# A graph attention kernel: an indirect gather moved ahead of an indirect scatter, and eight extra matmuls per tile

## The chip, the cores and the metric

The kernel runs on one core of a Trainium2 chip. The metric is the device time of one execution in microseconds (us), lower is better. Times of the kernel before are the median of three runs; rows are from one profiled execution.

## The reference, cut to what matters

One layer of graph attention over 100,000 nodes with 256 features and 8 heads, 25,000 edges sorted by destination, plus a self edge per node:

```python
h = relu(layernorm(x))
xp = (h @ W).reshape(n, H, HD)
e = leaky_relu(a_src[src] + a_dst[dst])        # src, dst: edges, then self edges
m = segment_max(e, dst)
ex = exp(e - m[dst])
alpha = ex / (segment_sum(ex, dst)[dst] + 1e-16)
msg = segment_sum(alpha[:, :, None] * xp[src], dst)
r = msg.reshape(n, D) + bias + h
out = x + (relu(layernorm(r) * ln_g + ln_b) @ W1 + b1 ... relu ...) @ W2 + b2
```

The part that matters here is the running softmax over the edges: several edges can have the same destination, in one tile or in neighbouring tiles.

## The kernel before, in words

The program has three stages in order. The first, about 0 to 945 us, goes over 196 chunks of 512 nodes: layer norm, three-part fp32r matmuls with W, and two row tables in device memory, `xp_rows` (features and scores) and `state_rows` (per node: 256 weighted features, 8 sums, 8 maxima, started from the self edge). The third, from about 2297 us, goes over the chunks again and does the two-layer network.

The second stage, with which the change has to do, goes over the edges in 196 tiles of 128 (partition p holds edges p*196 to p*196+195, so one tile holds one edge per partition, and neighbours in a tile's column order are far apart in the list, while a partition's neighbours in time are near). For each tile:

- GpSimd issues four indirect DMAs, in the order of its `step` at line 636: the scatter of the tile's new rows into `state_rows` (L646), the gather of the old rows of a later tile into `old` (L658), and the gathers of source features `xg` (L669) and destination scores `ag` (L670) of a tile far ahead. Every fourth step has a copy of four index columns (L632), and every fourth another (L687); each is 0.20 us long in the trace. In GpSimd's step s the scatter is of tile s-13, the gather of old rows of tile s-11, and `xg`, `ag` are of tile s.
- TensorE, in its `step` at line 734, works on tile c = s-12: one matmul sums the weights of equal destinations (L744, into bank `pS`), two link the state of the two tiles before (L749, L750, `pS`), and three make the row link in bank `pF`: identity times `old` (L754), and the new rows of the two tiles before through masks (L756, L759). L754 waits for the gather; L759 waits for the new rows of tile c-1. Then come four matmuls of 512 columns for the maxima (L772, L773, `pG`), in every fourth step four transposes of scores (L780), and the message sum of tile c (L787, `pV`).
- VectorE, in its `step` at line 794: the state of tile c from `old` and `pS` (L804, waits for the gather and for L750), two small operations (L813, L815), then the new row of tile c-1 (L821, releases the scatter L646), small operations up to the weight (L833 to L843), the weighted features (L847), the kept row (L849, waits for the row link), a reduction over `pG` (L855) and in every fourth step four score operations (L862 to L870), for which the transposes L780 wait. Such a step is called the fourth step below.
- ScalarE makes the masks (L717 to L721) two tiles ahead, and two small pieces of the state (L701, L703).

A gather of tile n must not read a row that the scatter of tile n-3 or an earlier one has yet to write; rows of tiles n-2 and n-1 come over the links. That is what its waits in the code say:

```python
if o.after(3):
    pool.wait_ge(stored, 16 * (o.n - 2))
```

The waits of the scatter are these; `new_made` is what L821 counts:

```python
pool.wait_ge(new_made, e.n + 1)
pool.wait_ge(state, STATE * e.n + 5)
if e.after(1):
    pool.wait_ge(stored, 16 * e.n)
```

Each engine's instructions run in order, and its waits hold back all that follows on it.

Of the kernel before, what the change touches and what calls it, by code (L numbers as in the profile page):

```python
# [5 lines left out]
P = 128  # L6
# [49 lines left out]
def gat_kernel(nc, x, src, dst, w, att_src, att_dst, bias, ln_g, ln_b, w1, b1, w2, b2, out):  # L56
# [21 lines left out]
    state_rows = nc.dram_tensor("state_rows", [NS, DS], F32, kind="Internal").ap()  # L78
    mask_rows = nc.dram_tensor("mask_rows", [P, C * 3 * P], BF16, kind="Internal").ap()

    with ExitStack() as whole:
# [12 lines left out]
        def own_wait(eng):  # L94


            eng.sem_inc(passed[eng])
# [10 lines left out]
        identb = sb("identb", [P, P], BF16)  # L108
# [437 lines left out]
        with ExitStack() as st:  # L546
            taken_x = sb("taken_x", [P, 8, 2], I32, st)
            taken_r = sb("taken_r", [P, 16, 2], I32, st)
# [79 lines left out]
            @block.gpsimd  # L628
            def _(pool):
                def take_x(s):  # L630
                    k = s.slot(8)
                    pool.tensor_copy(taken_x[:, k:k + 4], x_index[:, bass.ds(s.n, 4)]).then_inc(x_taken, 4)  # L632

                take_x(Place(0, 0, True, False))

                def step(at):
                    ahead, g, t, o, e = at(-1), at(0), at(10), at(11), at(13)
                    if e.live:
                        k = e.slot(4)

                        pool.wait_ge(new_made, e.n + 1)
                        pool.wait_ge(state, STATE * e.n + 5)
                        if e.after(1):
                            pool.wait_ge(stored, 16 * e.n)
                        own_wait(pool)
                        pool.indirect_dma_start(state_rows, bass.IndirectOffsetOnAxis(taken_r[:, e.slot(16), 1:2], 0), new[:, k], None).then_inc(stored, 16)  # L646
                    if o.live:
                        k = o.slot(4)
                        if o.after(3):

                            pool.wait_ge(stored, 16 * (o.n - 2))
                        if o.after(4):

                            pool.wait_ge(row_linked, o.n - 3)
                            pool.wait_ge(state, STATE * (o.n - 4) + 1)
                        pool.wait_ge(r_taken, (o.n - k) + 4)
                        own_wait(pool)
                        pool.indirect_dma_start(old[:, k], None, state_rows, bass.IndirectOffsetOnAxis(taken_r[:, o.slot(16), 0:1], 0)).then_inc(old_landed[k], 16)  # L658
                    if g.live:
                        k = g.slot(4)  # L660
                        pool.wait_ge(x_taken, (g.n - k) + 4)
                        if g.after(8):

                            pool.wait_ge(scored, SCORE * (g.n - k - 4))
                        if g.after(16):

                            pool.wait_ge(weighed_ready, g.n - 15)
                        own_wait(pool)
                        pool.indirect_dma_start(xg[:, g.slot(16)], None, xp_rows, bass.IndirectOffsetOnAxis(taken_x[:, g.slot(8), 0:1], 0)).then_inc(x_landed[g.slot(8)], 16)  # L669
                        pool.indirect_dma_start(ag[:, g.slot(16)], None, xp_rows, bass.IndirectOffsetOnAxis(taken_x[:, g.slot(8), 1:2], 0),  # L670
                                                element_offset=H).then_inc(x_landed[g.slot(8)], 16)
                    if ahead.slot(4) == 0 and (ahead.looped or 0 < ahead.n < C):
                        if ahead.after(8):

                            k = ahead.slot(8)
                            for i in range(4):
                                pool.wait_ge(x_landed[k + i], 4 * (ahead.n - 8 - k) + 32)
                            own_wait(pool)
                        take_x(ahead)
                    if t.live and t.slot(4) == 0:  # L680
                        k = t.slot(16)
                        if t.after(16):
                            for i in range(4):
                                pool.wait_ge(old_landed[i], 4 * (t.n - 12))
                            pool.wait_ge(stored, 16 * (t.n - 12))
                            own_wait(pool)
                        pool.tensor_copy(taken_r[:, k:k + 4], row_index[:, bass.ds(t.n, 4)]).then_inc(r_taken, 4)  # L687
                pipeline(pool, step, C, DEPTH, 16)
                pool.wait_ge(stored, 16 * C)

# [41 lines left out]
            @block.tensor  # L732
            def _(pe):
                def step(at):
                    c, u = at(12), at(5)
                    if c.live:
                        j, k = c.slot(2), c.slot(4)
                        k1, k2 = (k + 3) % 4, (k + 2) % 4
                        pe.wait_ge(masks_ready, 3 * c.n + 1)
                        pe.wait_ge(we_ready, (c.n - k) + 4)  # L740
                        if c.after(1):
                            pe.wait_ge(state, STATE * (c.n - 1) + 1)
                            pe.wait_ge(ws_copied, c.n)
                        nc.tensor.matmul(pS[:, A2:A2 + H], m32[:, k, 0], we[:, c.slot(16)], start=True, stop=True).then_inc(ws_summed, 1)  # L744
                        if c.after(1):

                            pe.wait_ge(state, STATE * (c.n - 1) + 5)
                            if c.after(2):
                                nc.tensor.matmul(pS[:, 0:A2], m32[:, k, 2], new[:, k2, D:DS], start=True, stop=False)  # L749
                            nc.tensor.matmul(pS[:, 0:A2], m32[:, k, 1], new[:, k1, D:DS], start=not c.after(2), stop=True).then_inc(state_linked, 1)  # L750
                        if c.after(1):
                            pe.wait_ge(kept_made, c.n)
                        pe.wait_ge(old_landed[k], 4 * (c.n - k) + 16)
                        ins = nc.tensor.matmul(pF[:, 0:D], ident[:], old[:, k, 0:D], start=True, stop=not c.after(1))  # L754
                        if c.after(2):
                            nc.tensor.matmul(pF[:, 0:D], m32[:, k, 2], new[:, k2, 0:D], start=False, stop=False)  # L756
                        if c.after(1):
                            pe.wait_ge(new_made, c.n)
                            ins = nc.tensor.matmul(pF[:, 0:D], m32[:, k, 1], new[:, k1, 0:D], start=False, stop=True)  # L759
                        ins.then_inc(row_linked, 1)  # L760
                    for i in range(4):
                        q = at(6 + i)
                        if q.live and q.slot(4) == 0:

                            k = q.slot(16) // 4 % 2
                            pe.wait_ge(apart_ready, q.n + 4)
                            pe.wait_ge(sT_ready, q.n + 4)
                            if q.after(4) or i > 1:
                                pe.wait_ge(largest, q.n + i - 1)
                            for h in range(2):  # L770
                                whole_bank = pG[i % 2][:, h].rearrange("p t n -> p (t n)")
                                nc.tensor.matmul(whole_bank, identb[:], apart[:, k], start=True, stop=False)  # L772
                                ins = nc.tensor.matmul(whole_bank, pick[:, 2 * i + h], sT[:, k], start=False, stop=True)  # L773
                            ins.then_inc(spread_out, 1)
                    if u.live and u.slot(4) == 0:
                        pe.wait_ge(scored, SCORE * (u.n + 4))
                        if u.after(4):
                            pe.wait_ge(sT_ready, u.n)
                        for t in range(4):
                            ins = nc.tensor.transpose(pE[0:A2, t * P:(t + 1) * P], score_parts[:, t].bitcast(F32), ident[:])  # L780
                        ins.then_inc(s_turned, 4)
                    if c.live:
                        j, k = c.slot(2), c.slot(4)
                        pe.wait_ge(weighed_ready, c.n + 1)
                        if c.after(1):
                            pe.wait_ge(new_made, c.n)
                        nc.tensor.matmul(pV[:, 0:D], m32[:, k, 0], weighed[:, j], start=True, stop=True).then_inc(summed, 1)  # L787
                pipeline(pe, step, C, DEPTH, 16)

            @block.vector  # L790
# [333 lines left out]
```

## Time and profile before

| | |
|---|---|
| median of three runs | 3699.02 us (3696.59 to 3701.26) |
| the profiled execution: its time, its span | 3698.67 us, 3696.8 us |
| busy share of the span: TensorE, VectorE, ScalarE, GpSimd | 88%, 72%, 62%, 66% |
| first gather of old rows to last (L658) | 977.2 to 2276.8 us |

Shares over the whole span mix three stages with different limits: TensorE is almost always busy in the first and third, and waits in the second. The second stage is read by itself below. A matmul in fp32 is shown as two records ("x2"), one after the other; some records of L772 are missing from the trace, which is why fewer are counted than there are.

### The profile page before, as it was taken

To read this page: it belongs to the slowest core of one execution; us is meant where nothing else is said; L and a number is where in the kernel's file an instruction comes from. 1 tells how busy PE (TensorE), PEld (TensorE's weight loads), DVE (VectorE), ACT (ScalarE), POOL (GpSimd) and SP (SyncE) were. 2 spreads that over 40 slices of the span, in tenths; PEclk is the share of its full clock that TensorE was granted. 3 is DMA by queue.
4 is the path that set the end of the run, shared out by engine and by line. 5 is a ranking of instruction groups with operands and counts; after the bars stand their busy time and mean duration, and the time that the engine had idled before them with its cause. 6 is when DMAs were issued, how large, how long until landed. Compare 5 with 4: busy or idle time off the path is not lost. (4 is left out here: it accounts for less than half of the span.)

```text
span 3696.8 us, 82948 instructions
## 1 busy us (share of the span) xinstructions
PE 3239.9 (88%) x20502; PEld 2807.3 (76%) x20572; DVE 2644.8 (72%) x8373; ACT 2301.4 (62%) x5441; POOL 2455.7 (66%) x2667
## 2 busy tenths in 40 slices
PE   6999999999577777777777775799999999999999
PEld 6999999999354555555555453699999999999998
DVE  7888888888455555555555554877777777777776
ACT  6999999999222222222222222888888888888885
POOL 3555555555565555655555553988888888888884
PEclk9999999999788777788787876899999999999999
DMA  6999999999422222222222222666666666666663
GB/s 237 378 379 379 379 380 379 380 378 372 138 78 82 73 77 78 77 81 76 78 76 77 80 73 80 218 229 230 225 230 227 226 231 224 227 229 224 229 230 115
DMA packets 295864, 754.02 MB, mean 204 GB/s; under 512 B 36791, under 2 KB 138805, under 8 KB 295733
## 3 DMA queue, kind: packets, MB, share of 16 engines
q1 hardware_dynamic: 261236, 669.95, 50.6%
q0 software_dynamic: 34496, 82.74, 7.9%
q14 instruction: 101, 0.82, 0.1%
q8 instruction: 31, 0.51, 0.1%
HBM read 384.59 MB, written 367.97 MB: 204 GB/s over the span
## 5 line engine op out<-in xcount | busy, mean ns | idle before, releaser
L525 PE MATMUL p<-wx,hT 128*128 128x272 f32 x4704 | 712.5, 293 | 0.0
L525 PEld LDWEIGHTS p<-wx,hT 128*128 128x128 f32 x4704 | 635.5, 189 | 0.0
L1097 PE MATMUL p<-nT,w1p 128*128 128x512 f32 x2352 | 610.6, 395 | 6.9 <-DVE uT L961 6.9
L1085 PE MATMUL p<-w2p,uT 128*128 128x256 f32 x4704 | 598.0, 283 | 0.9 <-DVE y L991 0.9
L1085 PEld LDWEIGHTS p<-w2p,uT 128*128 128x128 f32 x4704 | 563.2, 189 | 1.2 <-issue 1.1
L1014 POOL TENSOR_TENSOR r<-hs_,msg 128x1024 f32<-128x1024 f32 x196 | 472.0, 2408 | 94.6 <-issue 58.4
L1097 PEld LDWEIGHTS p<-nT,w1p 128*128 128x128 f32 x2352 | 429.2, 188 | 92.9 <-issue 7.1
L701 ACT ACTIVATE stt<-pS 128x8 f32<-128x8 f32 x196 | 34.7, 177 | 727.8 <-DVE stt L804 720.4
L459 POOL TENSOR_TENSOR norm<-ven,half 128x4 f32<-128x4 f32 x196 | 203.3, 1037 | 416.5 <-issue 374.6
L1017 POOL TENSOR_TENSOR xb<-xs_,b2b 128x1024 f32<-128x1024 f32 x196 | 469.9, 2398 | 0.0
L646 POOL DMA_INDIRECT state_rows<-new,taken_r x196 | 198.0, 1010 | 366.6 <-DVE weight L843 201.3
L961 DVE SCALAR_TENSOR_TENSOR uT<-p,uT 128x512 fp32r<-128x512 f32 x392 | 270.9, 692 | 234.3 <-ACT uT L1044 233.7
L1060 ACT ACTIVATE hs_<-xs_,norm_ 128x256 f32<-128x256 f32 x784 | 406.8, 603 | 27.2 <-DMA xs_<-in_x 22.8
L499 ACT ACTIVATE hs<-xs,norm 128x256 f32<-128x256 f32 x784 | 405.8, 595 | 14.1 <-DVE norm L388 14.1
L1035 ACT ACTIVATE rn<-r,nmn,rsn 128x256 f32<-128x256 f32 x784 | 406.6, 595 | 11.0 <-DVE nmn L983 10.8
L754 PE MATMUL pF<-old,ident 128*128 128x256 f32 x392 | 169.3, 521 | 251.8 <-DMA old<-state_rows,taken_r 251.1
L804 DVE TENSOR_TENSOR stt<-old,pS 128x16 f32<-128x16 f32 x195 | 33.4, 171 | 444.5 <-DMA old<-state_rows,taken_r 310.7
L1044 ACT ACTIVATE uT<-p 128x512 fp32r<-128x512 f32 x392 | 231.8, 592 | 191.8 <-PE p L1099 191.8
L991 DVE TENSOR_TENSOR y<-p,xb 128x512 f32<-128x512 f32 x392 | 269.1, 687 | 48.5 <-PE p L1085 48.5
L381 DVE TENSOR_TENSOR hT<-pt,hT 128x512 fp32r<-128x512 f32 x392 | 251.5, 684 | 58.6 <-ACT hT L492 58.5
L953 DVE BATCH_NORM_STATS2 sta_<-r 128x6 f32<-128x256 f32 x784 | 273.6, 411 | 25.4 <-POOL r L1014 25.4
L773 PE MATMUL pG<-sT,pick 128*128 128x512 f32 x392 | 275.7, 762 | 1.3 <-ACT apart L729 1.3
(147 smaller groups left out, 7054.5 us busy)
## 6 DMA issues: line engine op xcount, KB each, us to landing
xp_rows<-ev SPq DMA_DIRECT2D x196, 544.0 KB, 4.4
state_rows<-es SPq DMA_DIRECT2D x196, 544.0 KB, 5.5
xs<-in_x SPq DMA_DIRECT2D x196, 512.0 KB, 6.2
xs_<-in_x SPq DMA_DIRECT2D x196, 512.0 KB, 3.3
msg<-state_rows SPq DMA_DIRECT2D x196, 512.0 KB, 5.5
out<-y SPq DMA_DIRECT2D x196, 512.0 KB, 4.4
mask_rows<-mk SPq DMA_DIRECT2D x49, 384.0 KB, 2.9
mks<-mask_rows SPq DMA_DIRECT2D x49, 384.0 KB, 3.4
```

What stands on the lines that cost most here:

```text
L499: ins = nc.scalar.activation(hs[:, j, q], xs[:, k, q], ACT.Relu, bias=norm[:, j, 1, q:q + 1], scale=norm[:, j, 0, q:q + 1])
L525: nc.tensor.matmul(p1[:, q, 0:DX], hT[d][:, j, c, q * P:(q + 1) * P], wx[e][:, c], start=(n == 0 and c == 0), stop=False)
L773: ins = nc.tensor.matmul(whole_bank, pick[:, 2 * i + h], sT[:, k], start=False, stop=True)
L953: ins = nc.vector.bn_stats(sta[:, j, q], r[:, k, q])
L961: nc.vector.scalar_tensor_tensor(uT[1][:, j, c], p2[:, c], 0.0, uT[0][:, j, c].bitcast(F32), ALU.max, ALU.subtract).then_inc(uT_low, 1)
L991: nc.vector.tensor_tensor(y[:, j, 2 * c:2 * c + 2], p3[:, c].rearrange("p (q n) -> p q n", q=2), xb[:, k, 2 * c:2 * c + 2], ALU.add).then_ ...
L1014: pool.tensor_tensor(r[:, k], hs[:, a.slot(2)], msg[:, k], ALU.add).then_inc(r_made, 1)
L1017: pool.tensor_tensor(xb[:, a.slot(8)], xs[:, k], b2b[:].rearrange("p (a n) -> p a n", a=1).broadcast_to([P, Q, D]), ALU.add).then_inc(xb_m ...
L1035: ins = nc.scalar.activation(rn[:, j, q], r[:, k, q], ACT.Identity, bias=nmn[:, k, q:q + 1], scale=rsn[:, k, q:q + 1])
L1060: ins = nc.scalar.activation(hs[:, j, q], xs[:, k, q], ACT.Relu, bias=norm[:, k, 1, q:q + 1], scale=norm[:, k, 0, q:q + 1])
L1085: ins = nc.tensor.matmul(p3[:, q // 2, (q % 2) * D:(q % 2 + 1) * D], uT[d][:, j, c, q * P:(q + 1) * P], w2p[e][:, c], start=(n == 0 and c ...
L1097: nc.tensor.matmul(p2[:, o_], w1p[e][:, c, o_ * P:(o_ + 1) * P], nT[d][:, j, c], start=(n == 0 and c == 0), stop=False)
```

## The change

On GpSimd the block that gathers the old rows of tile s-11 comes first in the step, ahead of the scatter of tile s-13; its waits are the same. On TensorE, between the state link (L750) with the wait for `kept_made` and the wait for the gathered rows, eight matmuls of bf16 identity by 512 columns are issued, into the bank `pF`, which the next matmul (L754, `start=True`) begins anew. Nothing reads them.

```diff
 def step(at):   # gpsimd
     ahead, g, t, o, e = at(-1), at(0), at(10), at(11), at(13)
+    if o.live:
+        k = o.slot(4)
+        if o.after(3):
+            pool.wait_ge(stored, 16 * (o.n - 2))
+        if o.after(4):
+            pool.wait_ge(row_linked, o.n - 3)
+            pool.wait_ge(state, STATE * (o.n - 4) + 1)
+        pool.wait_ge(r_taken, (o.n - k) + 4)
+        own_wait(pool)
+        pool.indirect_dma_start(old[:, k], None, state_rows, ...).then_inc(old_landed[k], 16)
     if e.live:
         ...
         pool.indirect_dma_start(state_rows, ..., new[:, k], None).then_inc(stored, 16)
-    if o.live:
-        ... (the same block)
     if g.live:
 
 # tensor, step of tile c
     if c.after(1):
         pe.wait_ge(kept_made, c.n)
+    for _ in range(8):
+        nc.tensor.matmul(pF[:].rearrange("p (t n) -> p t n", t=4), identb[:],
+                         identb[:].rearrange("p (t n) -> p t n", t=1).broadcast_to([P, 4, P]), start=True, stop=True)
     pe.wait_ge(old_landed[k], 4 * (c.n - k) + 16)
     ins = nc.tensor.matmul(pF[:, 0:D], ident[:], old[:, k, 0:D], start=True, stop=not c.after(1))
```

## Rows read from the trace of the kernel before

**Rows 1.** Busy us by stretch: PE, PEld, DVE, ACT, POOL; granted clock, DMA share, GB/s.

```profile
0.00:940.00 940.00, 903.09 (x7844) 898.50 (x7844) 799.91 (x2833) 829.57 (x1964) 471.21 (x805) 1.00 0.96 363
977.20:2284.80 1307.60, 963.34 (x3609) 673.24 (x3678) 739.58 (x2583) 292.37 (x1116) 756.20 (x856) 0.80 0.27 76
```

**Rows 2.** Gather L658: min/median/max ns, first and last start; its landing.

```profile
L658 POOL DMA_INDIRECT old<-state_rows,taken_r x196: 964/974/988, 977.2 to 2276.8; - x196
...
DMA to landing us min/median/max: 2.8/2.8/3.9
```

**Rows 3.** Waits, 1400 to 2000: us in total, times, longest.

```profile
DVE stt L804 <- DMA old<-state_rows,taken_r: 145.8, 65, 3.7
...
DVE stt L804 <- PE pS L750: 60.7, 24, 3.1
```

**Rows 4.** Timeline, 1615 to 1622: start, duration, [idle before, releaser].

```profile
1615.59 1.00 POOL L646 DMA_INDIRECT state_rows<-new,taken_r  x1 [1.29 <-DVE weight L843]
...
1616.89 0.97 POOL L658 DMA_INDIRECT old<-state_rows,taken_r  x1 [0.31 <-issue]
...
1619.42 0.94 POOL L670 DMA_INDIRECT ag<-xp_rows,taken_x  x1 [0.30 <-issue]
...
1619.74 0.17 DVE L804 TENSOR_TENSOR stt<-old,pS 128x16 f32<-128x16 f32 x1 [2.23 <-DMA old<-state_rows,taken_r]
...
1620.40 0.41 DVE L821 TENSOR_TENSOR new<-kept,pV 128x256 f32<-128x256 f32 x1
...
1621.85 1.00 POOL L646 DMA_INDIRECT state_rows<-new,taken_r  x1 [1.28 <-DVE gain L839]
```

**Rows 5.** Timeline of TensorE at full clock, a step that didn't wait for the gather.

```profile
1658.90 0.67 PE L754 MATMUL pF<-old,ident 128*128 128x256 f32 x2
...
1660.14 0.70 PE L759 MATMUL pF<-new,m 128*128 128x256 f32 x2
1660.67 0.38 PE L772 MATMUL pG<-apart,identb 128*128 128x512 bf16 x1
...
1661.12 0.39 PE L772 MATMUL pG<-apart,identb 128*128 128x512 bf16 x1
...
1661.59 0.69 PE L787 MATMUL pV<-weighed,m 128*128 128x256 f32 x2
...
1662.47 0.37 PE L750 MATMUL pS<-new,m 128*128 128x16 f32 x2
```

**Rows 6.** Timeline of TensorE: L754 to L759 with no wait between.

```profile
1678.14 0.67 PE L754 MATMUL pF<-old,ident 128*128 128x256 f32 x2 [2.47 <-DMA old<-state_rows,taken_r]
...
1679.15 0.70 PE L759 MATMUL pF<-new,m 128*128 128x256 f32 x2
```

**Rows 7.** Timeline of a fourth step, VectorE and TensorE.

```profile
1652.20 0.17 DVE L804 TENSOR_TENSOR stt<-old,pS 128x16 f32<-128x16 f32 x1 [2.15 <-DMA old<-state_rows,taken_r]
...
1653.62 1.06 PE L759 MATMUL pF<-new,m 128*128 128x256 f32 x2
...
1657.29 0.60 PE L780 MATMUL pE<-ident,score_parts 128*16 128x128 f32 x4 [0.88 <-DVE score_parts L870]
...
1658.53 0.38 PE L750 MATMUL pS<-new,m 128*128 128x16 f32 x2
...
1659.01 0.17 DVE L804 TENSOR_TENSOR stt<-old,pS 128x16 f32<-128x16 f32 x1 [1.78 <-PE pS L750]
```

**Rows 8.** Timeline of TensorE: one whole pass from L787 to L787.

```profile
1683.49 0.96 PE L787 MATMUL pV<-weighed,m 128*128 128x256 f32 x2
...
1689.82 0.63 PE L787 MATMUL pV<-weighed,m 128*128 128x256 f32 x1
```

**Rows 9.** Busy time and granted clock of two short stretches.

```profile
1646.10:1649.40 3.30, 3.30 (x9) 2.02 (x8) 2.82 (x11) 1.04 (x4) 1.49 (x4) 0.50 0.08 20
...
1683.60:1690.40 6.80, 6.80 (x20) 5.10 (x20) 3.70 (x12) 2.28 (x7) 1.96 (x3) 0.50 0.16 51
```

**Rows 10.** Timeline of TensorE: the wait ahead of a slow stretch.

```profile
1645.70 0.92 PE L754 MATMUL pF<-old,ident 128*128 128x256 f32 x2 [2.12 <-DMA old<-state_rows,taken_r]
```

More of the change, by code:

```diff
@@ L637, in step @@
                     ahead, g, t, o, e = at(-1), at(0), at(10), at(11), at(13)
[L638 to L646, printed above, removed]
                     if o.live:
@@ L658, in step @@
                         pool.indirect_dma_start(old[:, k], None, state_rows, bass.IndirectOffsetOnAxis(taken_r[:, o.slot(16), 0:1], 0)).then_inc(old_landed[k], 16)
+                    if e.live:
+                        k = e.slot(4)
+                        pool.wait_ge(new_made, e.n + 1)
+                        pool.wait_ge(state, STATE * e.n + 5)
+                        if e.after(1):
+                            pool.wait_ge(stored, 16 * e.n)
+                        own_wait(pool)
+                        pool.indirect_dma_start(state_rows, bass.IndirectOffsetOnAxis(taken_r[:, e.slot(16), 1:2], 0), new[:, k], None).then_inc(stored, 16)
                     if g.live:
@@ L752, in step @@
                             pe.wait_ge(kept_made, c.n)
+                        for _ in range(8):
+                            nc.tensor.matmul(pF[:].rearrange("p (t n) -> p t n", t=4), identb[:], identb[:].rearrange("p (t n) -> p t n", t=1).broadcast_to([P, 4, P]), start=True, stop=True)
                         pe.wait_ge(old_landed[k], 4 * (c.n - k) + 16)
```

## The prediction, on record before the changed kernel ran

> **What bounds the kernel now.** I read the busy time by stretch first [rows 1]. From 0 to 940 us TensorE is busy 903 of 940 us at a granted clock of 1.00. Between the first and the last gather of old rows it is busy 963 of 1307.6 us and the clock is 0.80 on average. The reader is to see there that no engine fills this second stage: the sum has to be made from one tile's chain. The change touches nothing outside this stage.
>
> The first and last start of the gather L658 give the stage's pace: (2276.8 - 977.2) / 195 = 6.66 us per tile [rows 2]. The waits [rows 3] tell who comes last: VectorE's L804, with which a tile's state begins, waited 65 times for the gathered rows and 24 times for TensorE's state link, of 89 tiles in that stretch. So the gather is last in about three steps of four.
>
> The timeline shows the loop [rows 4]. From the scatter to the gather behind it 1616.89 - 1615.59 = 1.30; from the gather to L804 1619.74 - 1616.89 = 2.85; from L804 to the end of L821, 1620.81 - 1619.74 = 1.07; from there to the next scatter 1621.85 - 1620.81 = 1.04. The sum is 6.26 us. The gather of a tile stands behind the scatter of two tiles before, and that scatter waits for L821, which stands behind the previous L804. The gather needs none of this for its data; it is the order that makes the loop.
>
> The fourth step has a longer chain [rows 7]: L804 to L804 takes 1659.01 - 1652.20 = 6.81, because the message sum waits for the transposes, these for L870, that for VectorE's reduction and in the end for the row link. Three steps of 6.26 and one of 6.81 make 6.40 on average; the rest to 6.66, 0.26 us, is TensorE at its lower clock, where a pass takes 6.33 us [rows 8], under a granted clock of 0.50 [rows 9].
>
> **The gather first.** GpSimd issues the same four transfers and the two copies per step; nothing is added. The gather is moved past the scatter alone, on one queue; SP's queue isn't touched. Behind the gather, and held back if it waits, are the scatter, `xg` and `ag`. Its wait is for the scatter of three tiles before, issued one step earlier with `xg` and `ag` in between: by the spacings of rows 4 (1.30, and 2.53 for the two gathers up to L670's start, then 0.94 + 0.30) the gather would start 1.30 + 1.26 + 1.24 = 3.80 us after that scatter. A transfer of its kind lands 2.8 us after issue [rows 2], so I take the wait as passed and cost it at nothing; the cover is the two source gathers. If it weren't passed, an instruction that was held shows 1.04 instead of 0.30 us before it starts, 0.74 us more.
>
> Is the gather then early enough? Count from L804 of tile n-2. The scatter of n-3 starts 1.07 + 1.04 = 2.11 later, the gather of n 3.80 behind it, at 5.91, and is in place at 5.91 + 2.85 = 8.76. Tile n's L804 would come two steps later, at about 11 us. It has 2.2 us to spare, so the gather is no longer last. GpSimd alone would need 3.83 + 0.94 + 0.30 + 0.10 (a copy of 0.20 us every second step) = 5.17 us per tile.
>
> **What is late next.** TensorE. A pass that didn't wait, at full clock: L754 to L759 1.01 [rows 6], L759 to L772 0.53, the four matmuls of 512 columns to L787 0.92, from L787 to the end of L750 1.25 [rows 5], sum 3.71. L754 followed L750's end at once there (1658.53 + 0.38 against 1658.90, [rows 5, 7]).
>
> **The eight matmuls.** They stand between L750 and L754, where TensorE now waits for the gather; without that wait nothing hides them, on any engine. The trace has no row of eight equal matmuls. The nearest is the pitch of L772: 0.45 us for two matmuls of 512 columns with their weight loads, 0.225 each [rows 5]. From below, 512 columns at 2.4 GHz are 0.213. From above, a record of one is 0.39 long [rows 5], which would hold if nothing overlapped. I take 0.22, near the pitch, so 8 x 0.22 = 1.76. An ordinary step is then 3.71 + 1.76 = 5.47, over GpSimd's 5.17.
>
> VectorE has to keep up: its L849 waits for the row link, 1.76 + 1.01 + 0.70 = 3.47 after the state link, and with L849 and the reduction L855 (0.42 and 1.22) it is done 5.1 after it. That is under 5.47 in an ordinary step.
>
> In the fourth step it isn't hidden. From the end of L759 (1653.62 + 1.06 = 1654.68) to the end of L750 (1658.91) go 4.23 us [rows 7], through L849, L870 and L780. With the matmuls ahead the step is 1.76 + 1.01 + 0.70 + 4.23 = 7.70: longer than 6.81, since the row link now ends later than L847 does. Four tiles: 3 x 5.47 + 7.70 = 24.11, that is 6.03 us per tile at full clock.
>
> **The clock.** At half clock a pass takes 6.33 instead of 3.71 us [rows 8, 9], and the eight matmuls twice 1.76, together 9.85 against 5.47: a microsecond at half clock does 0.555 of one at full clock and loses 0.445. Before, waits of TensorE absorbed much of it; now all counts. What precedes a fall is a wait: L754 waited 2.12 us at 1645.70 [rows 10] and from 1646.1 the clock is 0.50 [rows 9]. After the change ordinary steps have no wait, and the fourth has one, between the four matmuls for the maxima and L780: 1657.29 - 1654.68 = 2.61, less 0.53 + 0.92 - 0.70 = 0.75 of work, 1.86 us. It is shorter than the 2.12, comes once in four tiles and stands between full work. Where TensorE is always busy the clock is 1.00 [rows 1]. I take a granted clock of 0.98 in the stage, 4% of the time at half: 6.03 x (1 + 0.04 x 0.445) = 6.14.
>
> **The sum.** (6.66 - 6.14) x 195 = 101 us less. The profiled execution took 3698.67 us for a span of 3696.8, 0.3 us from the median of 3699.02; so 3598 us.
>
> The first stage shows that full-size loads lie beside matmuls: loads were busy 898 and matmuls 903 of the same 940 us [rows 1]. The Trainium skill (TensorE: Matmul & The Clock Gate, Part 3, "The mechanism") says otherwise, and its rule speaks against this change: a weight load overlaps running matmuls only where its row group differs, which never holds for full-size loads. By that page's load time of columns / 1.2, 107 ns for 128, and its 215.7 ns per matmul of 512 columns, the eight would be an estimated 2.58 us, and the sum 3598 + 0.82 x 195 = 3758 instead of 3598. The trace disagrees with the rule, and I go by the trace; rival 2 below prices it from rows.
>
> **The rivals.**
>
> (1) The clock, on the slower side. If each fourth step's wait brings a slow stretch of 6.8 us as in rows 9, four tiles lose 6.8 x 0.445 = 3.03: (24.11 + 3.03) / 4 = 6.79, +25 us, 3724. It decides from 4 x 0.63 / 0.445 = 5.7 us at half clock per four tiles, a granted clock of 0.89 in the stage. If it stays at 0.80, 24.11 / (1 - 0.4 x 0.445) / 4 = 7.33, 3830. For it speaks that a wait remains; against it that the wait is shorter and rarer. Chance 0.12.
>
> (2) The eight overlap with nothing, their weight loads neither. At the whole record of 0.39 they take 3.12, four tiles 24.11 + 5.44 = 29.55, 7.39 each, 3841. Rows 1 and the pitch of 0.45 speak against it. Chance 0.03.
>
> (3) GpSimd becomes the bound: the gather is held by `stored`, and 0.74 us are added, 5.17 + 0.74 = 5.91, with the scatter's own wait as well 6.2 or so. 6.25 us per tile give 3619. The 3.80 against 2.8 speaks against it. Chance 0.08.
>
> (4) The reorder doesn't advance the gather, for a wait in the chain that I don't see. Then the loop of 6.26 stays, the matmuls fill TensorE's wait, the fourth step is 7.70: 26.48 / 4 = 6.62, -8 us, 3691. Nothing in rows 4 speaks for it. Chance 0.03.
>
> **How the numbers follow.** My forecast, 3598, has 0.74. Its own range is 3565 (full clock and 0.213 per matmul: 5.41 and 7.64 make 5.97, -135) to 3640 (a granted clock of 0.94, or some steps late). Rival 3 lies inside. To leave out no more than 2 in 10 the range goes from 3562 up to 3680, which takes in a part of the clock's rival with slow stretches behind half of the fourth steps (6.41, 3650). No change that this kernel's measurement can tell is within 0.2%, 7.4 us. Faster 0.83 (forecast, rival 3, part of 4), same 0.03, slower 0.14 (rivals 1 and 2).
>
> **What would show it.** In the profile after: 195 gathers L658 at about 6.1 us pace; waits of L754 and L804 for the gathered rows near zero, L804 waiting for L750 instead; eight records at a pitch of 0.22 ahead of L754; steps of 5.5, 5.5, 5.5 and 7.7; one wait of L780 of 1.9 us; a granted clock over 0.95. It is wrong if the clock is below 0.89, if the eight have a pitch of 0.3 or more, or if GpSimd has a wait of its own ahead of the gather. The first and third stages stay as they are.

## The result and the profile after

The changed kernel takes 3510.19 us (3505.59 to 3516.42, four runs) against 3700.14 us (3696.59 to 3704.02) of the kernel before on the same chip: 0.9488 of its time, 95% interval 0.9468 to 0.9507. That is 190 us less, where 101 were forecast, and below the range of 3562 to 3680. The direction was right, the size was not.

By stretch, after (columns as in [rows 1]); the first line is the untouched first stage, the second the stage of the change:

```profile
0.00:940.00 940.00, 902.97 (x7844) 898.35 (x7844) 799.47 (x2831) 829.75 (x1964) 471.87 (x805) 1.00 0.96 363
977.20:2100.00 1122.80, 1033.47 (x5151) 693.51 (x5244) 746.58 (x2583) 292.55 (x1116) 758.53 (x855) 0.97 0.31 89
```

The first stage is as it was. TensorE is now busy 92% of the second, at a granted clock of 0.97 instead of 0.80. The gathers of old rows, now at L649, and the waits of 1400 to 2000 us, which answer to [rows 2] and [rows 3]:

```profile
L649 POOL DMA_INDIRECT old<-state_rows,taken_r x196: 943/969/1211, 977.7 to 2093.7; - x196
```

```profile
...
DVE stt L806 <- PE pS L750: 72.7, 86, 2.0
PEld pE L782 <- DVE score_parts L872: 56.7, 26, 2.7
DVE kept L851 <- PE pF L761: 52.7, 86, 2.1
PE pE L782 <- DVE score_parts L872: 45.8, 26, 2.3
...
POOL state_rows L658 <- DVE gain L841: 39.9, 34, 1.7
...
POOL old L649 <- DVE new L837: 12.6, 20, 0.8
...
DVE stt L806 <- DMA old<-state_rows,taken_r: 7.3, 6, 2.0
...
POOL old L649 <- DMA state_rows<-new,taken_r: 2.8, 3, 1.0
```

(From here on line numbers of the changed kernel are two higher behind the new matmuls: the state L804 is L806, the row link L754, L756, L759 is L756, L758, L761, the transposes L780 are L782.) The pace is (2093.7 - 977.7) / 195 = 5.72 us per tile, from 6.66: 0.94 x 195 = 183 us, which is the whole difference of the two spans (3696.8 - 3514.6 = 182.2). The state waits for the gather 6 times instead of 65, and 86 times for TensorE: the gather is no longer last.

A fourth step and the ordinary step behind it in the timeline of TensorE, start and duration, with one row of its weight loads (PEld), against [rows 5 to 7]:

```profile
1606.39 1.89 PE L754 MATMUL pF<-identb 128*128 128x512 bf16 x8
...
1612.81 0.60 PE L782 MATMUL pE<-ident,score_parts 128*16 128x128 f32 x4 [2.30 <-DVE score_parts L872]
...
1614.16 1.50 PEld L754 LDWEIGHTS pF<-identb 128*128 128x128 bf16 x8
1614.28 1.89 PE L754 MATMUL pF<-identb 128*128 128x512 bf16 x8
1616.00 0.59 PE L756 MATMUL pF<-old,ident 128*128 128x256 f32 x2
1616.43 0.59 PE L758 MATMUL pF<-new,m 128*128 128x256 f32 x2
1616.86 0.59 PE L761 MATMUL pF<-new,m 128*128 128x256 f32 x2
1617.29 0.38 PE L774 MATMUL pG<-apart,identb 128*128 128x512 bf16 x1
...
1618.21 0.59 PE L789 MATMUL pV<-weighed,m 128*128 128x256 f32 x2
...
1619.01 0.37 PE L750 MATMUL pS<-new,m 128*128 128x16 f32 x2
1619.23 1.89 PE L754 MATMUL pF<-identb 128*128 128x512 bf16 x8
```

The eight matmuls take 1616.00 - 1614.28 = 1.72 us, 0.215 each, with their weight loads (PEld) beside them. The ordinary step is 1619.23 - 1614.28 = 4.95 us, where 5.47 were forecast; the pass without the eight is 4.95 - 1.72 = 3.23, where 3.71 were forecast. The reader is to see where the 0.52 are: from L756 to L761 0.86 (forecast 1.01), from there to L774 0.43 (0.53), from L774 to L789 0.92 (0.92), from L789 to the next first matmul 1.02 (1.25), and 0.04 in the eight. Counted from 1000 to 2050 us, the ordinary steps average 5.02 us and the fourth 7.96; the 28 fourth steps wholly at full clock take 7.29 (forecast 7.70).

### The profile page after: what moved, and what is told of

It reads as the page before. It is cut to its first block and busy times, and to the rows that moved or that the text cites. A ratio compares the mean times of both kernels' runs of the same rounds, so it can differ in the third digit from the quotient of the medians.

```text
span 3514.6 us, 85903 instructions
## 1 busy us (share of the span) xinstructions
PE 3311.2 (94%) x22044; PEld 2828.0 (80%) x22140; DVE 2650.5 (75%) x8373; ACT 2301.8 (65%) x5441; POOL 2461.6 (70%) x2667
## 5 line engine op out<-in xcount | busy, mean ns | idle before, releaser
L754 PE MATMUL pF<-identb 128*128 128x512 bf16 x1568 | 398.7, 400 | 0.0
L658 POOL DMA_INDIRECT state_rows<-new,taken_r x196 | 195.1, 995 | 142.3 <-DVE gain L841 70.5
L754 PEld LDWEIGHTS pF<-identb 128*128 128x128 bf16 x1568 | 161.5, 112 | 155.6 <-issue 28.7
L364 DVE BATCH_NORM_STATS2 sta<-xs 128x6 f32<-128x256 f32 x784 | 273.8, 412 | 3.5 <-DMA xs<-in_x 3.5
```

Source lines behind the costliest of these rows:

```text
L364: ins = nc.vector.bn_stats(sta[:, j, q], xs[:, k, q])
L754: nc.tensor.matmul(pF[:].rearrange("p (t n) -> p t n", t=4), identb[:], identb[:].rearrange("p (t n) -> p t n", t=1).broadcast_to([P, 4, P ...
```

## The experiments

All start from the changed kernel, and all but one have the gather first. Pace is the first to the last gather of old rows over 195, clock is that of 980 to 2050 us, and pitch is the most frequent distance of the first two matmuls of the row link (L754 and L756 of before) at full clock; 0.51 and 0.52 are one value, read to 0.01.

| kernel | time, us | ratio to before, 95% interval | pace | clock | pitch |
|---|---|---|---|---|---|
| changed kernel | 3510.19 | 0.9488 (0.9468 to 0.9507) | 5.72 | 0.97 | 0.43 |
| gather_first_only | 3482.22 | 0.9395 (0.9379 to 0.941) | 5.56 | 0.87 | 0.51 |
| eight_only | 3705.24 | 1.0 (0.9987 to 1.0013) | 6.71 | 0.91 | 0.43, 0.54 |
| two | 3485.05 | 0.9408 (0.9384 to 0.9432) | 5.56 | 0.90 | 0.43, 0.54 |
| four | 3486.88 | 0.9409 (0.9393 to 0.9425) | 5.59 | 0.91 | 0.43 |
| twelve | 3680.51 | 0.9922 (0.9897 to 0.9946) | 6.56 | 0.96 | 0.43 |
| eight_narrow | 3476.38 | 0.9387 (0.9361 to 0.9412) | 5.53 | 0.88 | 0.52 |
| eight_late | 3538.25 | 0.9556 (0.9536 to 0.9577) | 5.83 | 1.00 | 0.51 |
| fill_fourth | 3463.15 | 0.9356 (0.9335 to 0.9376) | 5.44 | 0.92 | 0.51 |
| eight_and_fill | 3489.28 | 0.942 (0.9399 to 0.944) | 5.58 | 1.00 | 0.43 |
| scores_first | 3446.17 | 0.9307 (0.9286 to 0.9327) | 5.37 | 0.90 | 0.51 |
| scores_first_four | 3447.68 | 0.9308 (0.9288 to 0.9328) | 5.38 | 0.98 | 0.43, 0.54 |

### The two parts alone

The change without its matmuls:

```diff
-                        for _ in range(8):
-                            nc.tensor.matmul(pF[:]..., identb[:], identb[:]..., start=True, stop=True)
```

> The gather first, without the eight matmuls. Theory A (the eight matmuls give TensorE's queue a lead, so that the weight loads and waits behind them are done in time; that is what shortened a pass at full clock from 3.71 to 3.23 us): without them L754 to L759 is again 1.02 us or so at full clock, 0.86 in the changed kernel. Theory B (the early gather alone did it): 0.86 here too. Both: GpSimd's four transfers, about 5.2 us, set the ordinary step, the fourth step is about 6.6, TensorE idles over 1 us per step and the granted clock falls below 0.90. Stage pace 5.6 to 6.0 us, time 3490 to 3570 us.

Measured 3482.22 us, 28 less than with the eight (0.9395 against 0.9488), and below the expected 3490 to 3570. Ordinary steps average 5.11 us, fourth ones 7.01 (6.39 in the twelve wholly at full clock). So the whole gain is the gather's, and the eight matmuls are a cost. Theory A is that the matmuls ahead of the row link let its weight loads begin early, theory B that the early gather alone made the pass shorter. The pitch is 0.51 or 0.52, as before, also in 88 of the 95 full-clock links that did not wait for the gather: theory B falls. Its waits of 1400 to 2000 us:

```profile
PEld pE L780 <- DVE score_parts L870: 65.6, 26, 2.7
...
PEld pF L759 <- DVE new L821: 53.5, 86, 2.0
...
PE pF L754 <- DMA old<-state_rows,taken_r: 41.5, 33, 3.6
DVE stt L804 <- DMA old<-state_rows,taken_r: 35.8, 32, 3.4
```

L759 now waits 86 times for the new rows of the tile before: TensorE starts the link as soon as its own state link is done, ahead of VectorE. And the gather is still last in about three steps of ten (32 waits of the state). The eight matmuls lie partly in these two waits, and the pass behind them is shorter and more of it at full clock. Together that is why they cost 0.16 us per tile and not 1.72; the shares weren't measured apart.

The eight with the gather in its old place (the block of the gather is again behind the scatter):

```diff
-                    if o.live:   # gather, first
-                        ...
                     if e.live:   # scatter
                         ...
+                    if o.live:   # gather
+                        ...
```

> The eight matmuls, with the gather in its old place. Both theories: the loop over scatter and gather keeps an ordinary step at 6.26 us, the matmuls lie in TensorE's wait, the clock rises above 0.90, the fourth step is 7.3 to 7.7. Pace 6.5 to 6.6, time 3665 to 3695 us. Theory A: the pass behind the matmuls is short only as far as the queue keeps its lead; since L754 still waits for the gather, L754 to L759 is 1.02, not 0.86. Theory B: 1.02 as well, as the gather is late.

Measured 3705.24 us, ratio 1.0: no change, where 5 to 35 us less were expected. The end of a fourth step and the start of the next:

```profile
1609.82 0.81 PE L782 MATMUL pE<-ident,score_parts 128*16 128x128 f32 x4 [2.29 <-DVE score_parts L872]
1610.43 1.06 PE L789 MATMUL pV<-weighed,m 128*128 128x256 f32 x2
...
1612.42 3.58 PE L754 MATMUL pF<-identb 128*128 128x512 bf16 x8
1615.79 1.06 PE L756 MATMUL pF<-old,ident 128*128 128x256 f32 x2
```

Behind the wait of 2.29 us in the fourth step the clock falls (0.50 from 1612.4 to 1616.0), and the eight take 3.37 us instead of 1.72, ahead of the row link for which VectorE waits. From state to state, the four steps from 1000 to 2050 us average 7.43, 7.02, 6.35 and 6.36 us, where before they were 7.67, 6.47, 6.37 and 6.38: what the higher clock gives back in the fourth step, 0.91 against 0.80 over the stage, is spent in the step behind it. The loop over the gather stays, as rival 4 of the prediction had it for this case: it gave 6.62, measured 6.71. The expectation had no slow stretch behind the fourth step. It also had L754 wait for the gather each time; 63 of the 125 full-clock links have the short pitch, each behind eight matmuls with the gather already there.

### How many

```diff
-                        for _ in range(8):
+                        for _ in range(4):     # four; 2 in two, 12 in twelve
```

> The gather first and twelve matmuls. The prediction's statement that every matmul counts fully: an ordinary step of 3.23 + 12 x 0.215 = 5.81 us, a fourth step of 7.29 + 0.86 = 8.15, pace 6.4, time about 3640 us, 130 us over the changed kernel. If GpSimd or VectorE set the ordinary steps of the changed kernel, less than that.

> The gather first and four matmuls instead of eight. Theory A: a pass of about 3.3 plus 0.86 stays below GpSimd's 5.2, so ordinary steps go by GpSimd at 5.2, the fourth step is 6.4 to 6.8; pace about 5.55 with the clock near 0.95, time 3470 to 3500 us, faster than with eight. Theory B: the same time. They differ if L754 to L759 lies between 0.86 and 1.02 (A with a lead too short) or at 0.86.

> The gather first and two full-width matmuls. They last 0.43 us, about as long as or longer than the eight narrow ones did. Theory A, lead in time: L754 to L756 is between 0.43 and 0.52 us at full clock, most often 0.43 where the gather is there. If it is a matter of the number of instructions, 0.52. Time 3470 to 3490 us.

With twelve, every ordinary step is 5.82 us on average (5.81 expected) and the fourth at full clock 8.13 (8.15): from eight on, each matmul counts fully, 4 x 0.215 = 0.86 against 6.56 - 5.72 = 0.84 in the pace. The time, 3681, is 41 us over what was expected, since the pace expected left out the slow fourth steps (mean 8.95). From none to four the time is level, 3482, 3485, 3487: there the matmuls lie in waits of TensorE, for the new rows and for the gather. The pitch goes by whether a wait came in between. With two, 86 of the 98 full-clock links that followed the extra matmuls without a wait have 0.43, and all 52 that had to wait for the gather have 0.54; with four it is 107 of 126 and 23 of 23, with eight 168 of 170 and none that waited. The eight narrow ones below, which last 0.2 us together, leave it at 0.52 with no wait either: eight short matmuls are not enough, two long ones (0.43 us) are.

### Where the pass gets shorter

```diff
-                            nc.tensor.matmul(pF[:]..., identb[:], identb[:]... .broadcast_to([P, 4, P]), start=True, stop=True)
+                            nc.tensor.matmul(pF[:, 0:16], identb[:], identb[:, 0:16], start=True, stop=True)
```

> The changed kernel with the eight matmuls 16 columns wide instead of 512, in the same place. Theory A (a lead of TensorE's queue in time shortens the pass): eight narrow ones last some 0.2 to 0.5 us and give little lead; L754 to L759 in undisturbed full-clock steps is about 1.0, L787 to the next L744 0.54. Theory B' (it is the presence of matmuls without waits there, or the changed weight in front of L754, whatever their length): 0.86 and 0.43 as in the changed kernel. Time by A 3485 to 3510 us, near the gather first alone or a little slower; by B' 3440 to 3470.

Pitch 0.52 (90 of the 102 full-clock links without a wait) and from L789 to L744 mostly 0.54, as theory A has it; theory B' (presence, not length) falls. The time, 3476.38 us, is 9 below what A gave, and 6 below the gather alone with intervals that overlap: the narrow ones simply cost nothing that can be told.

```diff
                             for h in range(2):
                                 whole_bank = pG[i % 2][:, h]
+# ahead of this loop, instead of ahead of the row link:
+                            for _ in range(8):
+                                nc.tensor.matmul(pG[i % 2][:, 0], identb[:], identb[:]... .broadcast_to([P, 4, P]), start=True, stop=True)
```

> The gather first, and the eight full-width matmuls behind the row link instead of ahead of it (into the bank that the first matmul for the maxima then begins anew). Theory A: the lead is gone ahead of them and there behind them: L754 to L759 at full clock 1.0 or more, L787 to L744 0.43. Theory B': both short. An ordinary step stays near 5.0 to 5.3, the fourth gets 0.3 to 0.6 shorter or stays, as VectorE gets its row link earlier and the maxima later. Time 3490 to 3520 us.

This is the sharpest of them. TensorE and its weight loads (PEld) in one pass of it:

```profile
1602.99 0.38 PE L750 MATMUL pS<-new,m 128*128 128x16 f32 x2
1603.18 0.30 PEld L754 LDWEIGHTS pF<-old,ident 128*128 128x128 f32 x2
1603.21 0.68 PE L754 MATMUL pF<-old,ident 128*128 128x256 f32 x2
...
1603.72 0.59 PE L756 MATMUL pF<-new,m 128*128 128x256 f32 x2
1604.59 0.30 PEld L759 LDWEIGHTS pF<-new,m 128*128 128x128 f32 x2 [0.68 <-DVE new L823]
1604.60 0.70 PE L759 MATMUL pF<-new,m 128*128 128x256 f32 x2 [0.28 <-DVE new L823]
...
1605.13 1.89 PE L771 MATMUL pG<-identb 128*128 128x512 bf16 x8
...
1607.54 0.43 PEld L789 LDWEIGHTS pV<-weighed,m 128*128 128x128 f32 x2
1607.78 0.59 PE L789 MATMUL pV<-weighed,m 128*128 128x256 f32 x2
...
1608.21 0.28 PE L744 MATMUL pS<-we,m 128*128 128x8 f32 x2
```

and the row link of the changed kernel:

```profile
1615.78 0.41 PEld L756 LDWEIGHTS pF<-old,ident 128*128 128x128 f32 x2
1616.00 0.59 PE L756 MATMUL pF<-old,ident 128*128 128x256 f32 x2
```

Ahead of the eight, L754 follows L750 with no wait, and L759 has waited for the new rows; their weight loads start 0.03 us (1603.18 and 1603.21) and 0.01 us (1604.59 and 1604.60) before their matmuls, and the pair lasts 0.68 to 0.70. Behind long matmuls the load starts 0.22 to 0.24 us ahead (1615.78 and 1616.00; 1607.54 and 1607.78), while the matmul before still runs, and the pair lasts 0.59. The short pitches moved with the eight: 0.51 in the link ahead of them, 0.43 from L789 to L744 behind them.

TensorE wasn't idle ahead of L754: L750 was there, with 16 columns. So work ahead is not enough, it has to be long. Counted over full-clock stretches, the load of L754 leads by 0.03 us behind L750 and by 0.02 behind the eight narrow ones; that of L789 leads by 0.11 behind the transposes of 128 columns, which already gives the pitch of 0.43, and by 0.23 behind a matmul of 512. Nor may the matmul itself have to wait: L787 of gather_first_only stands behind 512 columns too, but mostly waits for VectorE's weighed features, and has 0.54 in 70 full-clock steps and 0.43 in 9.

The Trainium skill (TensorE: Matmul & The Clock Gate, Part 2, "Step-by-step: what each phase is for") says that the queue pulls weight loads ahead of matmuls in flight where the row groups don't conflict or the load goes to the background weight buffer. The rows agree that full-size loads are pulled ahead, and show how far; which of the two conditions held they don't show. The time is 3538.25 us, above the expected 3490 to 3520: L759's wait for the new rows now comes ahead of the eight and isn't covered by them, ordinary steps are 5.55 us. The clock is 1.00 all the same: from 1000 to 2050 us TensorE's longest idle time is 0.62 us here, and 2.30 in the changed kernel.

### The clock, and the fourth step

Eight more matmuls in the fourth step, ahead of its wait for the scores, into the bank of the transposes; in fill_fourth they are the only ones, in eight_and_fill they are added to the changed kernel:

```diff
-                        pe.wait_ge(scored, SCORE * (u.n + 4))
                         if u.after(4):
                             pe.wait_ge(sT_ready, u.n)
+                        for _ in range(8):
+                            nc.tensor.matmul(pE[:]..., identb[:], identb[:]... .broadcast_to([P, 4, P]), start=True, stop=True)
+                        pe.wait_ge(scored, SCORE * (u.n + 4))
```

> The changed kernel plus eight more full-width matmuls in the fourth step alone, ahead of its wait for the scores. They lie in a wait of 2 us, and if they hold the clock at full speed (granted over 0.99 in the stage), the pace is what the full-clock steps of the changed kernel give, (3 x 5.00 + 7.29) / 4 = 5.57 instead of 5.73: 3510 - 31 = 3479 us. That would be the price of the falls of the clock behind the fourth step. If the falls cost nothing, 3510; if the filling delays the transposes, above.

> The gather first, and eight full-width matmuls only in the fourth step, ahead of its wait for the scores, into the bank of the transposes, where TensorE idles 2 us anyway. If the lower clock is what is left to win, the granted clock rises from 0.87 to above 0.93 and the pace falls from 5.565 to 5.4 to 5.5, 3450 to 3470 us; if the clock costs nothing because GpSimd's 5.2 us set the ordinary steps, 3475 to 3490.

In eight_and_fill the stage runs at full clock:

```profile
980.00:2050.00 1070.00, 1059.30 (x5509) 700.12 (x5509) 732.93 (x2526) 288.04 (x1096) 745.10 (x844) 1.00 0.32 92
```

All 47 fourth steps are at full clock, 7.34 us on average instead of 7.96, the ordinary ones are unchanged at 5.02. Time 3489.28 us, where 3479 was expected, so what the clock still cost the changed kernel is 21 us, 0.14 us per tile; the prediction had 0.11. The fill did nothing else for the fourth step: at full clock it was 7.29 without it. In fill_fourth the same raises the clock from 0.87 to 0.92, where over 0.93 was expected, and takes 19 us off the gather alone, to 3463.15, inside the expected 3450 to 3470.

The fourth step's chain itself:

```diff
                     # vector, step: the score operations (u) go from behind the reduction to ahead of it
+                    if u.live and u.slot(4) == 0:
+                        ...  # raw, score, score_parts
                     for i in range(4):
                         ...  # tensor_reduce over pG
-                    if u.live and u.slot(4) == 0:
-                        ...
```

> The gather first, no extra matmuls, and on VectorE the four score operations of the fourth step ahead of the reduction over pG. If the fourth step's chain over the reduction is what keeps it long, the transposes start about 1.1 us earlier and the fourth step is 5.2 to 5.6 instead of 6.39 at full clock; the step is then set by GpSimd's 5.2 everywhere. Pace about 5.3 instead of 5.565: 3482 - 52 = 3430 us. If something else holds the transposes, no change.

> The scores ahead of the reduction, with four full-width matmuls. TensorE waits 0.3 to 0.8 us for the gather in scores_first, so the four (0.86) are half hidden, and the shorter pass gives 0.3 to 0.5 back; GpSimd's 5.2 stay. Pace 5.3 to 5.4, time 3430 to 3455 us: no clear difference from 3446.

scores_first has no extra matmuls and takes 3446.17 us, 0.9307 of before, the fastest of all with scores_first_four. It was expected at 3430. Its fourth step is 5.83 us at full clock instead of 6.39, not the 5.2 to 5.6 expected, and the pace 5.37 (5.3 expected). Waits of 1400 to 2000 us:

```profile
DVE stt L804 <- DMA old<-state_rows,taken_r: 90.1, 82, 3.4
PE pF L754 <- DMA old<-state_rows,taken_r: 87.2, 86, 3.6
```

The gather is last again: the step has come down nearly to GpSimd's four transfers, which the prediction put at 5.17. Four matmuls on top raise the clock to 0.98 and change nothing (3447.68), since TensorE is no longer what sets the pace.

## Why the prediction was right and wrong

- **What bounds, and the gather first: right.** The gather was last, and its place in the order made it so: gather_first_only has the whole gain. Moved, it is early enough for the changed kernel (7.3 us of waits of the state for it in 600); without the eight it is last again in 32 steps there. The gather's own wait for the scatter, put at nothing, is 2.8 us in those 600, and 18.2 us in 12 waits over the whole stage; 12.6 us in the 600 are put down to VectorE's L837, in 20 waits. Rivals 3 and 4 did not come: GpSimd waits for VectorE by up to 1.7 us ahead of the scatter (39.9 us in 600), so it has time to spare, and the pace is below rival 4's 6.62.
- **The eight: right.** 1.72 us against 1.76, their weight loads beside the matmuls; rival 2 fell.
- **What is late next: TensorE, right; its pass of 3.71 us, wrong.** This is the step that failed: the term was mis-sized, and measured 3.23. The prediction added it up from [rows 5, 6], from pieces whose weight loads had started only with their matmul, behind a wait or behind L750's short matmuls: 1.01 for the link instead of 0.86, 0.53 instead of 0.43 behind it, and 0.08 more from L787 to L750. The last 0.15 was L754 starting 0.37 us after L750 [rows 5, 7], read as following at once: the trace of before has the gathered rows landing at 1658.76 and L754's load starting at 1658.87, so the gather had held it. In gather_first_only most undisturbed steps have 0.22 there, so this part has not to do with the eight. With 0.04 from the eight the sum is 0.52 for the step shown. On average an ordinary step was 0.47 less than forecast (5.00 at full clock), a fourth step 0.41 (7.29 for 7.70): (3 x 0.47 + 0.41) / 4 = 0.46 per tile, that is 89 us; the clock took 6 of them back (0.14 for 0.11). By the pace the forecast missed by (6.14 - 5.72) x 195 = 82 us, and by the medians by 88.
- **A row that spoke against 3.71 was there.** The pass of [rows 8] had no wait and took 6.33 us at a granted clock of 0.50. Half of it, an estimate of the same pass at 1.00, is 3.17, near the 3.23 measured. For the same reason a microsecond at half clock loses about 0.5 and not 0.445.
- **The fourth step: right** in kind, and in its wait: 1.86 us forecast, 45.8 / 26 = 1.76 on average, 2.30 in the one shown.
- **The clock: right.** 0.97 for 0.98; 0.14 us per tile shown by eight_and_fill for 0.11. Rival 1 did not come, but 19 of the 47 fourth steps weren't wholly at full clock.
- **The range: too narrow below.** It took the pass of the rows as fixed and let the price of a matmul, the clock and late steps move, but nothing that makes the pass shorter.

What the prediction did not ask is whether the eight are worth having. They are not: the gather alone is 28 us faster. Its own full-clock terms would have said so, as a pass of 3.71 lies under GpSimd's 5.17 and with the eight doesn't.

Why four matmuls cost as little as none isn't split further here: what they fill and what they lengthen was read from the means of the steps only.

## What to carry to other kernels

Matmuls timed in a stream that stops and starts, or behind very short ones, carry weight loads that aren't hidden, here 0.08 to 0.11 us each. Removing a wait alone doesn't hide them (gather_first_only), long matmuls right ahead do; so a sum of such pieces is an upper bound, and a pass that ran without a wait is the better source. Matmuls that nothing reads paid only inside a wait that stays, and with GpSimd as the next bound (here 5.2 us) they gave nothing even there: scores_first_four has a clock of 0.98 for 0.90 and the same time. After a move, look for the one step in four with a longer chain: reordering VectorE there gave 36 us, holding the clock there 19.

## What the runs showed of the hardware

- A weight load of fp32 128 x 128 starts 0.21 to 0.24 us ahead of its matmul behind matmuls of 256 or 512 columns, 0.11 behind transposes of 128, and 0.00 to 0.03 behind matmuls of 16 columns or behind a wait. Two fp32 records of 256 columns then have a pitch of 0.43, 0.43 and 0.51 to 0.54 us.
- Two matmuls of 512 columns ahead (0.43 us) are enough for the short pitch, in 86 of 98 full-clock links without a wait; a wait between them and the link undoes it (0.54 in 52 of 52).
- A higher granted clock is not a gain by itself: 0.80 to 0.91 gave a ratio of 1.0 (eight_only), and the fastest kernels have 0.90 and 0.98.
